# One-hots for a gather on TensorE: distances by ScalarE for all 49 tiles, one comparison by VectorE for seven of them

**Profile.** The page is one execution under the profiler, slowest core; times in us unless marked ns, Lnnn a source line. Parts: engine busy times, 40 slices in busy tenths (PEclk is TensorE's granted clock), DMA queues, the critical chain, the costliest instruction groups (busy, mean ns, idle before and its releaser), DMA issues.

```text
span 1123.3 us, 19946 instructions
## 1 busy us (share of the span) xinstructions
PE 793.2 (71%) x5034; PEld 448.8 (40%) x5038; DVE 905.0 (81%) x2678; ACT 857.2 (76%) x1274; POOL 820.7 (73%) x835
## 2 busy tenths in 40 slices
PE   6505877877686886876877868868768588831597
PEld 6502434433343443443433435434334344420355
DVE  7599888888697996986978869969788699875474
ACT  4654989888699696995996979969869789810375
POOL 5477777777777777777777777777777777774772
PEclk9956999999899898997997989989979999975699
DMA  7719877777688675876876768768767787774353
GB/s 196 191 62 293 238 220 213 224 221 220 184 242 231 199 239 169 265 208 180 252 226 187 239 196 251 228 176 248 221 192 239 199 241 230 215 228 153 94 150 101
DMA packets 80151, 232.02 MB, mean 207 GB/s; under 512 B 19318, under 2 KB 39286, under 8 KB 66871
## 3 DMA queue, kind: packets, MB, share of 16 engines
q1 hardware_dynamic: 53143, 174.44, 48.6%
q0 software_dynamic: 26768, 56.54, 21.6%
q10 hardware_dynamic: 144, 0.13, 0.1%
HBM read 115.40 MB, written 115.65 MB: 206 GB/s over the span
## 4 chain that ended last, share of the span: by engine, by line
POOL 65%; issue 22%; DVE 5%; PE 3%; DMA 2%; ACT 0%; POOLq 0%; ACTq 0%; DVEq 0%; SPq 0%
POOL ring L498 62%; POOL ring L527 4%; PE pM L721 2%; DMA ring<-B_rows,src_t 1%; DVE ring L1115 1%; DVE edges L1028 1%; DVE AB L1018 1%; DVE AB L1034 1%; PE pT L712 1%; DMA X<-x_dram 0%; ACT AB L551 0%; DVE oh_lo L1064 0%; PE pO L872 0%; DMA ring<-run_rows,end_i 0%; DVE stats L918 0%
## 5 line engine op out<-in xcount | busy, mean ns | idle before, releaser
L498 POOL DMA_INDIRECT ring<-B_rows,src_t x760 | 756.3, 995 | 243.9 <-issue 228.6
L789 PE MATMUL pM<-edges,AB 128*128 128x384 bf16 x2352 | 598.0, 338 | 0.0
L789 PE MATMUL pM<-edges,tiles 128*128 128x384 bf16 x1176 | 399.2, 339 | 218.8 <-DVE edges L1054 169.8
L607 ACT ACTIVATE edges<-w_both,tiles 128x384 bf16<-128x384 f32 x840 | 441.3, 601 | 112.4 <-PE pM L789 110.3
L1115 DVE SCALAR_TENSOR_TENSOR ring<-ring,drop 128x128 f32<-128x128 f32 x760 | 260.0, 342 | 100.7 <-DMA ring<-B_rows,src_t 71.5
L610 ACT ACTIVATE edges<-edges,ones 128x1920 bf16<-128x1920 bf16 x168 | 318.4, 1895 | 5.5
L789 PEld LDWEIGHTS pM<-edges,AB 128*128 128x128 bf16 x2352 | 236.6, 101 | 143.8 <-issue 20.7
L1127 DVE SCALAR_TENSOR_TENSOR ring<-ring,keep 128x128 f32<-128x128 f32 x832 | 285.7, 343 | 0.0
L789 PEld LDWEIGHTS pM<-edges,tiles 128*128 128x128 bf16 x1176 | 117.6, 100 | 368.8 <-DVE edges L1054 216.0
L1054 DVE TENSOR_SCALAR edges<-pT,tiles 128x384 bf16<-128x384 f32 x336 | 204.5, 609 | 37.8 <-issue 37.8
L1064 DVE TENSOR_TENSOR oh_lo<-pO,lo_b 128x512 bf16<-128x512 f32 x208 | 141.9, 682 | 17.9 <-PE pH L752 15.3
(11 more groups left out here) (144 smaller groups left out, 383.7 us busy)
## 6 DMA issues: line engine op xcount, KB each, us to landing
run_rows<-ring SPq DMA_DIRECT2D x103, 1024.0 KB, 5.0
ring<-edge_attr_dram SPq DMA_DIRECT2D x104, 448.0 KB
ring<-B_rows,src_t POOLq DMA_INDIRECT x760, 3.1
ring<-edge_attr_dram SPq DMA_DIRECT2D x104, 60.0 KB
X<-x_dram SPq DMA_DIRECT2D x6, 448.0 KB, 6.8
B_rows<-AB SPq DMA_DIRECT2D x7, 256.0 KB, 2.6
out_dram<-ring SPq DMA_DIRECT2D x7, 256.0 KB, 2.8
B_rows<-AB SPq DMA_DIRECT2D x7, 192.0 KB, 2.7
```

The lines of the kernel that those rows point to most:

```text
L498: pool.indirect_dma_start(gat[:, s, j, :], None, B_rows, bass.IndirectOffsetOnAxis(ap=src_t[:, k0 + j:k0 + j + 1], axis=0)).then_inc(signa ...
L607: ins = act.activation(oh_act[r][:, k, :], names_sb, ACT.Abs, bias=node_neg[:, t:t + 1])
L789: mm = pe.matmul(pGT[q], B_parts[part][:, t, :], hot, start=(t == 0 and part == 0), stop=(t == NT - 1 and part == 2))
```

**Timings so far.**

- median of 3 runs: 1,121.91 us (1,121.83 to 1,125.55)
- the profiled execution: 1,125.08 us, its span 1,123.3 us
- VectorE (DVE) busy: 905.0 us, 81%
- ScalarE (ACT) busy: 857.2 us, 76%
- GpSimd (POOL) busy: 820.7 us, 73%
- TensorE (PE) busy: 793.2 us, 71%
- chain that ended last: line 498 (GpSimd's gathers): 62% of the span
- chain that ended last: issue: 22% of the span

**Reference program.**

```python
h = jnp.maximum(_layernorm(x, axis=-1), 0.0)
# first layer
xi, xj = h[dst], h[src]
msg = jnp.concatenate([xi, xj - xi], axis=-1) @ W.T + b
agg = jax.ops.segment_max(msg, dst, num_segments=6250)
x = x + relu(agg)
# second layer: its sum over edges runs in the same loop
agg = jax.ops.segment_sum(edge_attr, dst, num_segments=6250)
```

**Change tried.** ScalarE now makes the distances of all 49 tiles, straight from the names in PSUM, and no longer copies the names to SBUF or runs the Relu. VectorE compares seven tiles of distances (2,688 bf16 elements in each partition) with zero, in place in SBUF, seven times in a pass; its 14 comparisons of 384 names in PSUM with a node number are gone. Two buffers of seven tiles are in use, and one pair of semaphores follows them. The histogram's matmuls now stand ahead of those of the same tile. The core of the diff:

```diff
@@ scalar
-            def one_hots(i, q, p):
-
-                n = (i - FIRST) * (NT // PERIOD) + p
-                r = (q * (NT // PERIOD) + p) % 2
+            def distances(i, q, p):
+
+                n = (i - FIRST) * PERIODS + p
+                r = (q * PERIODS + p) % 2
                 if since(i, FIRST + 1) or p > 1:
-                    act.wait_ge(oh_act_used, n - 1)
-                for k in range(BY_ACT):
+                    act.wait_ge(hot_used, n - 1)
+                for k in range(PERIOD):
                     t = p * PERIOD + k
-                    ins = act.activation(oh_act[r][:, k, :], names_sb, ACT.Abs, bias=node_neg[:, t:t + 1])
-                ins.then_inc(oh_far, 1)
-                act.wait_ge(oh_far, n + 1)
-                act.activation(oh_act[r], oh_act[r], ACT.Relu, bias=ones[:, 0:1], scale=-1.0
-                               ).then_inc(oh_act_ready, 1)
+                    ins = act.activation(hot[r][:, k, :], names[q], ACT.Abs, bias=node_neg[:, t:t + 1])
+                ins.then_inc(far_ready, 1)
...
-                act.activation(names_sb, names[q], ACT.Copy).then_inc(names_taken, 1)
-                act.wait_ge(names_taken, i - FIRST + 1)
-                for p in range(NT // PERIOD):
-                    one_hots(i, q, p)
+                for p in range(PERIODS):
+                    distances(i, q, p)
@@ tensor
+                    if t < SLOTS:
+                        histogram(i - FIRST, t)
+                    if k == 0:
+                        pe.wait_ge(hot_ready, (i - FIRST) * PERIODS + p + 1)
                     for part in range(3):
-                        mm = pe.matmul(pGT[q], B_parts[part][:, t, :], hot,
+                        mm = pe.matmul(pGT[q], B_parts[part][:, t, :], hot[(q * PERIODS + p) % 2][:, k, :],
                                        start=(t == 0 and part == 0), stop=(t == NT - 1 and part == 2))
...
+                    if k == PERIOD - 1:
+                        mm.then_inc(hot_used, 1)
-                    if t < SLOTS:
-                        histogram(i - FIRST, t)
@@ vector
-            def one_hot(i, q, m):
...
-                dve.tensor_scalar(oh_dve_at(q * (used + 1) + m), names[q], node_col[:, t:t + 1],
-                                  None, ALU.is_equal).then_inc(oh_dve_ready, 1)
+            def one_hots(i, q, p):
+
+                at = hot[(q * PERIODS + p) % 2].rearrange("p k e -> p (k e)")
+                dve.wait_ge(far_ready, (i - FIRST) * PERIODS + p + 1)
+                dve.tensor_scalar(at, at, 0.0, None, ALU.is_equal).then_inc(hot_ready, 1)
...
-                elif j < CHUNK - 1 and since(i, FIRST - 1) and not (isinstance(i, int) and i == LOOPS - 1):
-                    if s == 0 and j == 1:
-                        dve.wait_ge(names_taken, i - FIRST + 2)
-                    lo, hi = DVE_SPLIT[s]
-                    m = lo + (j // 2 if j < CHUNK - 2 else 3)
-                    if m < hi:
-                        one_hot(i + 1, 1 - q, m)
+                elif j in (1, 5) and since(i, FIRST - 1) and not (isinstance(i, int) and i == LOOPS - 1):
+                    p = s * 2 + j // 4
+                    if p < PERIODS:
+                        one_hots(i + 1, 1 - q, p)
```

More of the change, by code:

```diff
@@ L33 @@
 ON_PE = 3
-BY_ACT, BY_DVE = 5, 2
-DVE_SPLIT = [(0, 4), (4, 8), (8, 11), (11, 14)]
+PERIOD = 7
 def peeled(engine, count):
@@ L188, in gnn_block @@
         one_hot = edges[:].bitcast(BF16).rearrange("p (r e) -> p r e", e=EPICK)
[L189 to L192, removed]
+        hot = [one_hot[:, PERIOD * r:PERIOD * (r + 1), :] for r in range(2)]
+        PERIODS = NT // PERIOD
+        assert NT == PERIOD * PERIODS
         names_row = sb("names_row", [1, EPICK])
-        names_sb = w0_both[:, 0:EPICK]
         spare = tiles4[:, NT * D // 2:4 * GROUP * D]
@@ L197, in gnn_block @@
         pe_srcT = spare[0:PE_TILES, PE_TILES:PE_TILES + P]
-        node_col = spare[:, PE_TILES + P:PE_TILES + P + NT]
-        node_neg = spare[:, PE_TILES + P + NT:PE_TILES + P + 2 * NT]
+        node_neg = spare[:, PE_TILES + P:PE_TILES + P + NT]
         node_i = sb("node_i", [P, NT], I32)
@@ L264, in gnn_block @@
         names_ready = sem("names_ready")
[L265 to L271, removed]
+        far_ready = sem("far_ready")
+        hot_ready = sem("hot_ready")
+        hot_used = sem("hot_used")
         gT_ready = sem("gT_ready")
@@ L594, in take_picked @@
             def take_picked(i, q):
-                act.wait_ge(picked[q], turn_of(i, q))
+                act.wait_ge(hot_used, (i - FIRST) * PERIODS + PERIODS)
                 act.activation(gT, pGT[q], ACT.Copy).then_inc(gT_ready, 1)
-            def one_hots(i, q, p):
-                n = (i - FIRST) * (NT // PERIOD) + p
-                r = (q * (NT // PERIOD) + p) % 2
+            def distances(i, q, p):
+                n = (i - FIRST) * PERIODS + p
+                r = (q * PERIODS + p) % 2
                 if since(i, FIRST + 1) or p > 1:
-                    act.wait_ge(oh_act_used, n - 1)
-                for k in range(BY_ACT):
+                    act.wait_ge(hot_used, n - 1)
+                for k in range(PERIOD):
                     t = p * PERIOD + k
-                    ins = act.activation(oh_act[r][:, k, :], names_sb, ACT.Abs, bias=node_neg[:, t:t + 1])
-                ins.then_inc(oh_far, 1)
-                act.wait_ge(oh_far, n + 1)
-                act.activation(oh_act[r], oh_act[r], ACT.Relu, bias=ones[:, 0:1], scale=-1.0
-                               ).then_inc(oh_act_ready, 1)
-            act.wait_ge(node_ready, 2)
+                    ins = act.activation(hot[r][:, k, :], names[q], ACT.Abs, bias=node_neg[:, t:t + 1])
+                ins.then_inc(far_ready, 1)
+            act.wait_ge(node_ready, 1)
             act.wait_ge(parts_ready, NG)
@@ L778, in _ @@
                     p, k = divmod(t, PERIOD)
[L779 to L788, removed]
-                        mm = pe.matmul(pGT[q], B_parts[part][:, t, :], hot,
[L790 to L796, removed]
                     if t < SLOTS:
                         histogram(i - FIRST, t)
+                    if k == 0:
+                        pe.wait_ge(hot_ready, (i - FIRST) * PERIODS + p + 1)
+                    for part in range(3):
+                        mm = pe.matmul(pGT[q], B_parts[part][:, t, :], hot[(q * PERIODS + p) % 2][:, k, :],
+                                       start=(t == 0 and part == 0), stop=(t == NT - 1 and part == 2))
+                    if k == PERIOD - 1:
+                        mm.then_inc(hot_used, 1)
                     if t == 2 * PERIOD and since(i, FIRST + 1):
@@ L957, in _ @@
                             ).then_inc(pe_src_picked, 1)
-            dve.tensor_copy(node_col, node_i[:]).then_inc(node_ready, 1)
             dve.tensor_scalar(node_neg, node_i[:], -1.0, None, ALU.mult).then_inc(node_ready, 1)
@@ L1042, in _ @@
                 split3(g)
-            def one_hot(i, q, m):
[L1046 to L1053, removed]
-                dve.tensor_scalar(oh_dve_at(q * (used + 1) + m), names[q], node_col[:, t:t + 1],
-                                  None, ALU.is_equal).then_inc(oh_dve_ready, 1)
-            def oh_dve_at(n):
-                return oh_dve[n % (2 * BY_DVE)]
+            def one_hots(i, q, p):
+                at = hot[(q * PERIODS + p) % 2].rearrange("p k e -> p (k e)")
+                dve.wait_ge(far_ready, (i - FIRST) * PERIODS + p + 1)
+                dve.tensor_scalar(at, at, 0.0, None, ALU.is_equal).then_inc(hot_ready, 1)
             def low_bits(i, s, h):
```

**Effect.** Run time went up by 5.4%.

The changed kernel took 1,183.29 us (median of 4 runs, 1,178.71 to 1,187.23) against 1,121.87 us for the kernel before (median of 4 runs by now): slower by a ratio of 1.0542, with an interval of 1.0517 to 1.0567. That is 61.4 us. The span of the profiled execution went from 1,123.3 to 1,185.5 us.

What follows compares the result with a forecast made beforehand. GpSimd's gathers were taken to bound the kernel. To the 1,121.87 us of the kernel before, 22 us for comparisons holding gathers were added, with nothing gained from relieving ScalarE: 1,143 us, range 1,118 to 1,175.

Steps and rivals of the forecast that it cites:

- GpSimd paces the kernel, so relief for ScalarE is worth nothing by itself: GpSimd's 760 gathers, about 1.25 us each, make up 950 us; taking 168 Relu passes off ScalarE gains nothing by itself.
- The in-place comparison holds the gathers: VectorE's one-input comparison, reading and writes SBUF alone, holds GpSimd's gathers as the two-input instruction does; 0.29 us each, 49 us for 168.
- The comparison takes 0.7 to 1.0 us, say 0.85: VectorE's in-place comparison of 2,688 bf16 elements, estimated at 1.4 to 3 times a one-input fp32 instruction's rate per element.
- The size: 22 us: Loss from 168 comparisons holding gathers: 49 us, lowered to 22 because recurrence steps showed 36 us where the same arithmetic gives 77.
- The strongest way to the other side, 1,104 us: Recurrence steps fall where no gather needs the port, saving half of 36 us; comparisons don't hold gathers; chance of faster 0.11.

**Why the prediction missed its size.**

The prediction was 1,143 us, with 1,118 to 1,175 as its range and 0.68 for slower. The direction and the kind of loss held; the measured 1,183.29 us lies above the range, because each comparison cost more than three times what was allowed for it.

**GpSimd paces the kernel, so relief for ScalarE is worth nothing by itself.** Right. ScalarE's busy time fell by 187 us (857.2 to 670.4) and VectorE's by 35, and the kernel became slower. From 300 to 900 us of both kernels nearly every gather waited for nothing but 0.30 us of issue. The 13 us by which the recurrence's steps held fewer gathers (below) come on top of this.

**The in-place comparison holds the gathers.** Right, and the main cause of the outcome. The mean gather went from 995 to 1,079 ns, 64 us over 760 of them, against 61.4 us of measured loss. With the comparison replaced by one of about the same length (817 against 874 ns) that reads PSUM and handles 640 elements, at the same place and with the same waits, the kernel took 1,106.75 us, 76.5 us less than the changed kernel, and its mean gather was 972 ns. The prediction had seen only two-input instructions do this; a one-input instruction between SBUF and SBUF does it too. The Trainium skill, "SBUF — State Buffer", section "Who interferes with whom", has both cases: VectorE's fast modes with two ports block GpSimd for the whole instruction, and two SBUF inputs contend with a GpSimd instruction that reads SBUF. The traces agree with both: a gather that met the one-input comparison near its start ended 0.82 us after it, and one beside a 1.09 us two-input instruction took 1.80 us. That the comparison ran in such a mode no row says; its pace fits, 3.2 elements per ns against 1.4 for the one-input fp32 instruction (832 elements in 0.59 us).

**The comparison takes 0.7 to 1.0 us, say 0.85.** Right in the number: 0.85 us as a rule, 0.874 on average. The way to it does not come out: 1.4 to 3 times the pace of the fp32 instruction gives 0.64 to 1.36 us for 2,688 elements. No run shows that factor's range; measured, it is 2.2. That 0.85 us was met is partly luck.

**The size: 22 us.** This is the step that failed; measured, it is 77 us. The prediction took each comparison to hold a gather at one moment in every period of 1.25 us, which made 49 us for 168, and then cut this to 22 us because the same arithmetic overrated the recurrence's own steps. Both were wrong. From 300 to 900 us every one of the 105 comparisons held a gather, for 0.45 us on average, where the prediction's 22 us allow 0.13 us and its uncut sum 0.29. By chance and one moment, 0.85 of 1.25 us, only 68% would have met one. There are two such moments: 60 of the gathers ended 0.82 us after the comparison, and 45 ended 0.12 us after it. From these distances the two lie 0.70 us apart, and from the second to the first of the next gather it is 0.55 us of the 1.25 (an estimate). By this estimate an instruction of 0.85 us is longer than either stretch and always meets one, while one of 0.50 us fits into both. With the comparison cut to half of its elements the kernel took 1,128.32 us, 47 of 111 comparisons held a gather, and one cost 0.09 us. The steps do meet gathers less often than chance, some 138 gathers for 1,020 steps before the change; what sets their phase was not tried, and their rate did not carry over to the comparisons.

**The strongest way to the other side, 1,104 us: steps that meet fewer gathers, and comparisons that don't hold them.** Its first half came true in the changed kernel as well: over the whole run the steps held gathers for 20 us instead of 33 (the time above the usual 0.947 us of the gathers that end 0.82 us after a step). Against this gain of 13 us stand the comparisons' 77 us, which makes 64 us of loss. The kernel whose comparison reads PSUM shows both halves together: 1,106.75 us, with the steps' holds down from 21 to 10 us between 300 and 900 us. So the change could have brought some 15 us, had the comparison not held GpSimd. Why the steps meet fewer gathers was not tried.

**What to carry to other kernels.**

When indirect gathers pace a kernel, look at which operands a VectorE instruction reads and writes before looking at its length: the 817 ns comparison from PSUM held no gather, and the 874 ns one in SBUF held 105 of 434. If it has to work in SBUF, keep each instruction short against the gathers' period and apart from others that hold them; here half the elements cost a fifth. A cut that hands its second part on later can cost more than it saves where the engine that waits for it carries the next work too, in a loop over two buffers: 90 us lay between the same halves side by side and two steps apart.

**What the runs showed of the hardware.**

A gather that meets such an instruction near its start waits until the run of them ends, not only the first one: in one case it began under a recurrence step, sat through two half comparisons without a gap between them, and took 1.91 us in place of 0.94. It then needed 0.81 to 0.82 us, nearly its whole usual time, so this hold falls near its beginning.

There is a second hold near its end: of the 105 gathers that whole comparisons held from 300 to 900 us, 45 ended 0.12 us after the comparison. The recurrence's steps, with two SBUF inputs, held gathers in the first way alone: in neither kernel did a gather show the second distance to a step without also showing the first to one.

The hold also goes the other way, for less: the 11 comparisons that began 0.53 to 0.73 us into a gather took 0.90 to 1.10 us in place of 0.85, and all ended 0.68 us after it. This was seen, not tried.
